# Perceiver block: the first batch's self projection moved into the last unit's slots 11 to 14, its normalisation and quantisation moved behind the loop

### What does this kernel compute?

```python
x = x + xattn(layernorm(x), ctx)      # 16 heads, softmax over 2048 keys, out projection
x = x + attn(layernorm(x))            # 4 local causal heads, 12 linear-attention heads,
                                      # then attn @ Wo + bo: the "self projection"
x = x + ffn(layernorm(x))             # rows and weight quantised to an FP6 grid in
                                      # blocks of 32 with a scale each, xd @ wd.T + bias
```

### What does the change do?

The self projection of the first batch, four chunks of the contraction, stood as two pairs in slots 113 and 115; now one chunk stands in each of slots 123 to 126, where a dummy stood. Slot 127 keeps its dummy. Of the 18 VectorE steps of the first batch's last layer (residual, layer norm, quantisation) 11 stood in slots 117 to 125 and 7 in the tail. Now steps 0 to 8 stand in the tail ahead of the second batch's self attention, and steps 9 to 17 behind it. The addition of the FFN bias, done by GpSimd before, becomes a matmul with the identity ahead of `ffn(0)`.

```diff
--- before.py
+++ after.py
@@ -92,7 +92,6 @@
 
 FIRST_QUANT = 5
 FFN_STEPS = FIRST_QUANT + QUANT_STEPS
-BIAS_STEP = 8
 
 
 ROWS_OUT = 68
@@ -110,15 +109,13 @@
 KV, KV_OUT = 104, 105
 LOC, LOC_OUT = 107, 108
 GLOB, GLOB_OUT = 110, 111
-SELF = (113, 115)
-
-FFN_AT = {0: 117, 1: 118, 2: 118, 3: 118, 4: 119}
-FFN_AT.update({n: 115 + n for n in range(5, 11)})
-FFN_IN_SLOTS = len(FFN_AT)
+
+SELF = range(123, 127)
+FFN_FIRST = 9
 
 ROWS_1 = (120, 124)
 CROSS_1 = (122, 126)
-KEEP_CLOCK = range(123, ALL_SLOTS)
+KEEP_CLOCK = range(127, ALL_SLOTS)
 QUERIES_MOVE, OUT_WEIGHT_LOAD = range(9, 9 + 3 * Q_COPIES, 3), 50
 
 TAIL_SIGNALS = (
@@ -482,13 +479,9 @@
             def ffn_power(b):
                 pool.wait_ge(rows_step[b], 4 - b)
                 power(b)
-                pool.wait_ge(done["rstd_tail"], 2 * b + 2)
+                pool.wait_ge(done["rstd_tail"], B + b + 1)
                 nc.gpsimd.tensor_scalar(rstd_scaled[:, b:b + 1], rstd[:, b:b + 1], 1.0 / FP6_MAX, None, ALU.mult
                                         ).then_inc(done["rstd_scaled"], 1)
-
-            def ffn_bias(b):
-                pool.wait_ge(rows_step[b], BIAS_STEP)
-                add_bias(2, b)
 
             pool.wait_ge(xn_ready, B)
             pool.wait_ge(rows_loaded, 16 * 3)
@@ -508,13 +501,10 @@
                 if LQK in slots:
                     pool.wait_ge(drained, W_DRAINED)
                     attn_ready(0)
-                if FFN_AT[3] in slots:
-                    ffn_power(0)
-                if FFN_AT[BIAS_STEP] in slots:
-                    ffn_bias(0)
             pool.wait_ge(mixed, B + QUARTERS - 1)
             attn_ready(1)
             norm_power(1)
+            ffn_power(0)
             ffn_power(1)
 
         @block.scalar
@@ -974,11 +964,13 @@
             def ffn(part, groups):
                 b, bank, cols = ffn_parts[part]
                 pe.wait_ge(done["quant_T_out"], b + 1)
+                if b == 0:
+                    nc.tensor.matmul(bank[:, cols], ident[:], bias_rows[:, 2, cols], start=True, stop=False)
                 for c in groups:
                     if b and c == C // 2:
                         pe.wait_ge(done["quant_T_late"], 1)
                     ins = nc.tensor.matmul(bank[:, cols], normT[:, b, c], wdT[:, c, cols],
-                                           start=c == 0, stop=c == C - 1)
+                                           start=c == 0 and b == 1, stop=c == C - 1)
                 if c == C - 1:
                     ins.then_inc(done["ffn_done"], 1)
 
@@ -1026,7 +1018,8 @@
                 if g == GLOB:
                     global_heads(0)
                 if g in SELF:
-                    self_proj(0, halves[SELF.index(g)])
+                    m = SELF.index(g)
+                    self_proj(0, range(m, m + 1))
                 if g in CROSS_1:
                     m = CROSS_1.index(g)
                     cross(1, range(m, m + 1))
@@ -1223,7 +1216,7 @@
                     variance(b, cross_bank[b][:]).then_inc(done["var_ready"], 1)
 
             def norm_rows(b):
-                dve.wait_ge(done["rstd_tail"], 2 * b + 1)
+                dve.wait_ge(done["rstd_tail"], b + 1)
                 normalise(b, cross_bank[b][:] if b else None).then_inc(done["norm_ready"], 1)
 
             def keep_rows():
@@ -1328,9 +1321,7 @@
             def final(part):
                 b, bank, cols = ffn_parts[part]
                 dve.wait_ge(done["ffn_done"], part + 1)
-                if b == 0:
-                    dve.wait_ge(done["bias_added"], B + 2)
-                else:
+                if b:
                     dve.wait_ge(done["rows_kept"], 2)
                 nc.vector.tensor_tensor(xt[:, b, cols], bank[:, cols], xt[:, b, cols], ALU.add
                                         ).then_inc(done["final"], 1)
@@ -1378,9 +1369,6 @@
                     soften_dots(0)
                 if g == KV_OUT:
                     kv_out(0)
-                for n in range(FFN_IN_SLOTS):
-                    if g == FFN_AT[n]:
-                        ffn_step(0, n)
 
             rows_1(C - 2)
             for t in range(UT):
@@ -1397,7 +1385,7 @@
             norm_rows(1)
             keep_rows()
             late_half(done["norm_T_half"], done["norm_T_late"])
-            for n in range(FFN_IN_SLOTS, FFN_STEPS):
+            for n in range(FFN_FIRST):
                 ffn_step(0, n)
             shift_global(1)
             gk_ready(1)
@@ -1405,6 +1393,8 @@
             soften_global(1)
             kv_out(1)
             soften_dots(1)
+            for n in range(FFN_FIRST, FFN_STEPS):
+                ffn_step(0, n)
             for n in range(1, FFN_STEPS):
                 ffn_step(1, n)
             late_half(done["quant_T_half"], done["quant_T_late"])
```

### What did one profiled run look like?

How to read it: one execution, slowest core, us unless ns; L and a number is a source line. 1 busy time by engine, 2 the same in 40 slices (tenths; PEclk the granted TensorE clock), 3 DMA queues, 4 the chain that set the end, 5 groups by cost and what they waited for, 6 DMA issues and landing times.

```text
span 365.9 us, 7702 instructions
## 1 busy us (share of the span) xinstructions
PE 353.8 (97%) x2737; PEld 282.6 (77%) x2737; DVE 237.9 (65%) x439; ACT 252.3 (69%) x1160; POOL 53.0 (14%) x61
## 2 busy tenths in 40 slices
PE   7899999999999999999999999989999999999895
PEld 7688788888888888888877887678888878655554
DVE  3887577765877687677663853563665536839484
ACT  4465488877887888778874887586897967923400
POOL 7002011121111111111111311001111101300000
PEclk9999999999999999999999999999999999999999
DMA  7993703464446446643636663572435342910001
GB/s 279 380 230 84 265 0 87 109 205 101 101 105 199 102 98 204 203 103 93 204 96 181 186 203 86 161 244 73 139 94 131 87 116 59 324 51 2 1 0 57
DMA packets 27926, 49.79 MB, mean 136 GB/s; under 512 B 4712, under 2 KB 8048, under 8 KB 26864
## 3 DMA queue, kind: packets, MB, share of 16 engines
q1 hardware_dynamic: 27872, 49.30, 46.3%
q10 hardware_dynamic: 16, 0.00, 0.0%
HBM read 23.60 MB, written 0.52 MB: 66 GB/s over the span
## 4 chain that ended last, share of the span: by engine, by line
PE 82%; DVE 7%; ACT 4%; issue 2%; SPq 2%; DMA 1%; POOL 0%; POOLq 0%; DVEq 0%; ACTq 0%
PE score L808 12%; PE att L815 8%; PE proj L727 7%; PE proj L739 7%; PE proj L737 7%; PE proj L738 7%; PE proj L728 7%; PE proj L729 7%; PE proj L718 4%; ACT ex L658 2%; PE score L782 2%; PE proj L752 2%; PE score L752 1%; DVE kS L1142 1%; PE proj L965 1%
## 5 line engine op out<-in xcount | busy, mean ns | idle before, releaser
L658 ACT ACTIVATE ex<-score,negmax 128x128 f32<-128x128 f32 x512 | 181.2, 379 | 45.6 <-DVE negmax L1346 44.7
L1346 DVE TENSOR_REDUCE negmax<-score 128x4 f32<-128x512 f32 x128 | 87.4, 686 | 62.1 <-PE score L808 61.8
L658 ACT ACTIVATION_READ_ACCUMULATOR ex<-score,negmax 128x1 f32 x512 | 111.3, 217 | 0.0
L460 POOL TENSOR_TENSOR vn<-v,rsums 128x512 f32<-128x512 f32 x31 | 36.0, 1162 | 234.7 <-DVE rsums L1357 234.7
L737 PE MATMUL proj<-wkv_hi,ctxT_hi 128*128 128x512 f32 (+1 forms) x144 | 53.4, 371 | 0.0
L739 PE MATMUL proj<-wkv_hi,ctxT_lo 128*128 128x512 f32 (+1 forms) x144 | 53.2, 369 | 0.0
L738 PE MATMUL proj<-wkv_lo,ctxT_hi 128*128 128x512 f32 (+1 forms) x144 | 53.1, 369 | 0.0
L727 PE MATMUL proj<-ctxT_hi,wkv_hi 128*128 128x512 f32 x128 | 50.8, 397 | 2.3 <-DVE kS L1142 1.2
L728 PE MATMUL proj<-ctxT_lo,wkv_hi 128*128 128x512 f32 x128 | 50.6, 396 | 0.0
L729 PE MATMUL proj<-ctxT_hi,wkv_lo 128*128 128x512 f32 x128 | 50.6, 395 | 0.0
L1151 DVE TENSOR_TENSOR v<-proj,bias_rows 128x512 f32<-128x512 f32 (+1 forms) x36 | 22.7, 631 | 21.6 <-PE proj L739 21.5
(11 more groups left out here) (248 smaller groups left out, 437.1 us busy)
## 6 DMA issues: line engine op xcount, KB each, us to landing
raw<-in_ctx SPq DMA_DIRECT2D x8, 1024.0 KB, 5.2
kS<-k_hi SPq DMA_DIRECT2D x120, 64.0 KB, 2.0
kS<-k_hi SPq DMA_DIRECT2D x60, 128.0 KB, 2.4
kS<-k_lo SPq DMA_DIRECT2D x58, 128.0 KB, 2.3
ex<-in_L_xattn_Wkv SPq DMA_DIRECT2D x2, 512.0 KB, 6.9
v<-in_L_xattn_Wq SPq DMA_DIRECT2D x1, 1024.0 KB, 9.7
ex<-in_L_xattn_Wkv SPq DMA_DIRECT2D x1, 1024.0 KB, 10.3
fw<-in_L_ffn_weight SPq DMA_DIRECT2D x1, 1024.0 KB, 8.0
```

What stands on the lines that cost most here:

```text
L460: nc.gpsimd.tensor_tensor(vn[:, q % 2].rearrange("p t (j d) -> p t j d", j=HG), v[:, u % 2, :, m * P:(m + 1) * P].rearrange("p t (j d) -> ...
L658: ins = nc.scalar.activation(ex[:, q % 2, t, j], score[t][:, j * TQ:(j + 1) * TQ], ACT.Exp, bias=negmax[:, t, j:j + 1], accum_out=sums[:, ...
L1346: nc.vector.tensor_reduce(negmax[:, t], score[t][:].rearrange("p (j q) -> p j q", j=HG), AX.X, ALU.max, negate=True).then_inc(maxed, 1)
```

### How fast was the old version?

| | us |
|---|---|
| median of three runs | 368.1 |
| the profiled execution's own time | 367.73 |
| its span | 365.9 |
| TensorE matmuls busy | 353.8 (97%) |
| ScalarE busy | 252.3 (69%) |
| VectorE busy | 237.9 (65%) |
| GpSimd busy | 53.0 (14%) |
| ScalarE busy in 315 to 320 us | 4.77 of 5.00 |
| granted TensorE clock | 1.00 of full in every stretch read |

### What was predicted before the run?

TensorE's matmuls were taken as the limit in slots 113 to 127. Self projection -3.64, late slots +1.7, VectorE's wait -0.2 and tail +0.45 gave -1.7 us, so 366.4 us; range 365.7 to 367.4.

### Did it help?

Faster: a run takes 0.74% less time than it did.

| | before | after |
|---|---|---|
| median, six runs each | 368.31 us | 365.5 us |
| lowest to highest | 367.75 to 368.86 | 365.13 to 366.15 |
| span of the profiled execution | 365.9 us | 363.5 us |
| TensorE matmuls busy | 353.8 us (97%) | 353.2 us (97%) |
| granted TensorE clock | 1.00 | 1.00 |

The ratio after to before is 0.9926, with a 95% interval of 0.9914 to 0.9938: 2.7 us less.

What follows compares the result with a forecast made beforehand.

Steps and rivals of the forecast that it cites:

- The self projection leaves slots 113 and 115: Slots 113 and 115: the first batch's self projection, 1.72 and 1.92 us on TensorE's chain, comes off, 3.64 us together.
- The chunks cost 1.7 us more than the dummies in slots 123 to 126: Slots 123 to 126: each chunk, about 0.86 us, replaces a dummy of 0.43 us, costing 4 x 0.43 = 1.7 us.
- No new wait for ScalarE: Slots 123 to 126: ScalarE, nearly full at 4.77 of 5 us, moves forward with the scores, adding no wait.
- VectorE's freedom is worth 0.2 us: Eleven fewer VectorE steps may shorten the 0.9 us wait before the second batch's first output projection; 0.2 us counted.
- The tail costs 0.45 us: Tail: quantisation steps spill 0.2 to 0.3 us, TensorE's transposes and bias matmul delay more; the larger delay counts, 0.45 us.
- the prediction's other side: ScalarE's exponentials hold the slots, nothing gained there, longer late slots and tail add: 369.3 us; chance of slower 0.05.

### Why the gain was larger than predicted

The main cause of the measured outcome: four dummies (filler matmuls, of together 1.9 us) went off TensorE's path in the late slots, and with them a wait of 0.91 us that VectorE's steps for the first batch had put on that path. The self projection itself was only carried to other slots. What the forecast had too small is the wait: it counted 0.2 us for it, and 1.05 us came. Putting the four dummies back into the kernel after raised its time from 0.9926 to 0.9976 of before, which is 1.8 us; taking VectorE's steps out of the slots alone, with all else as before, made the kernel 0.8 us faster (367.31 against 368.12 us) and removed the wait, and its profile was 1.05 us shorter from slot 111's scores to the tail (38.37 against 39.42 us).

- **The self projection leaves slots 113 and 115, -3.64 us.** Nearly right: the slots shortened by 3.44 us. The missing 0.2 us is the scores of slot 116, which now follow the mix and take 0.55 instead of 0.36 us. The 0.2 us had been counted with the self projection, but it belongs to whatever comes behind the mix. The Trainium skill, TensorEngine Tiling (Array Packing), section Key Properties, says that a change of the tiling mode drains TensorE; the trace agrees in so far as the groups behind the mix, whose tiles are 128 x 32, are 0.2 us longer than the same groups elsewhere (0.55 against 0.35 us for scores, 0.63 against 0.43 us for a dummy). That a drain is their reason is not shown.
- **The chunks cost 1.7 us more than the dummies in slots 123 to 126.** Right: 6.92 - 5.20 = 1.72 us.
- **No new wait for ScalarE.** Right for the kernel after, and for the reason given, that ScalarE's work moves forward with the scores. With the VectorE steps and the dummies out and the self projection left in slots 113 and 115, ScalarE's exponentials were on the chain and 0.5 us were lost (366.39 against 365.86 us, intervals overlapping; 0.7 to 1.1 us by the profiles). But the slack was read at the wrong place. The prediction looked at the last mixes, with over 2 us. Nearer is the output projection's second chunk in slot 126, whose input VectorE copies right behind the reciprocal that waits for ScalarE: in the kernel before that copy ended 0.5 us ahead of the chunk (317.29 and 317.82 us), after 2.25 us (313.52 and 315.77). With the dummies alone taken out, that chunk waited, and only 0.8 us came.
- **VectorE's freedom is worth 0.2 us.** This is the step that failed: the term was mis-sized, and measured 1.05 us. The 0.91 us wait had been read, and only a part of it was put down to VectorE, with no sum for the part. Of the 1.05 us, 0.91 are the wait and 0.15 the first matmul behind it, which took 0.95 instead of 1.10 us. Two things were behind the wait. Step 5, 0.67 us in slot 120, stood right ahead of the last value tile's eviction at 311.44 us, for which the output projection waits; with steps 5 to 10 each moved one slot on, the wait was 0.30 us. And steps 1 to 3 in slot 118 and the value eviction behind them held the maximum of slot 119 to 308.28 us although its scores ended at 307.37; in the kernel after, it ran 0.34 us behind its scores (304.55 after 304.21), not 0.91. ScalarE's exponentials follow that maximum, and VectorE stood 0.58 us for them ahead of step 5. This second part is read from the trace and not tested by itself. With all the steps out there was no wait in four profiles; in a second profile of the kernel after, where VectorE again stood for ScalarE there (0.81 us), 0.24 us were left.
- **The tail costs 0.45 us.** Too much: it cost 0.1 us. The nine last steps of the first batch were priced at 5.98 us from the soften step's end at 342.97, and would have spilled over by 0.2 to 0.3 us. They did not: the nine short steps ahead of the attention took less than the seven long ones, so that the attention's first maximum started 8.38 us after the tail's first statistics instead of 8.65, the soften step ended 0.2 us earlier by the same measure (14.91 instead of 15.09), and the nine late steps, 346.19 - 340.23 = 5.96 us, ended as the second batch's self projection did. On TensorE the first batch's transposes started 0.25 us later after the same point (20.85 instead of 20.60 us), not 0.4 to 0.5. They and the bias matmul, 348.55 - 347.59 = 0.96 us instead of the 0.87 counted, did take TensorE's 0.91 us of idle time. But the ten dummies behind them stand in the way by less than their modelled end at 356.47 says: the second batch's weights loaded at 356.19, 0.05 us after their input was ready.

The two errors, 0.85 us too little gain at the wait and 0.35 us too much loss in the tail, less the 0.2 us behind the mix, make the 1.0 us between -1.7 and -2.7. The 369.3 us of the prediction's other side were given without a sum: with nothing gained in slots 113 and 115 its own terms add to 368.1 + 1.7 - 0.2 + 0.45 = 370.05 us.

### What carries over to other kernels?

A wait that stands on the critical engine is to be followed back through the program order of the engine that ends it: here one 0.67 us instruction for another batch stood in front of a 0.42 us eviction, and TensorE paid 0.6 us for it. What a part is worth depends on which engine has slack: by the profiles the dummies' removal was worth 0.64 us alone, 0.62 us with VectorE's steps out, and 1.3 to 1.7 us once the self projection was moved too, which let ScalarE start earlier (by the measured times 0.8, 1.4 and 1.8 us, uncertain by 0.4 to 0.7 us each). Slack is to be read at the first instruction that waits for an engine, through every copy between them. And a filler costs its length only where the engine has nothing to wait for, so it is to be priced in the kernel as it will be.

### What did the runs show of the hardware that was not expected?

A VectorE instruction took 1.61 instead of 0.74 us, and another 0.90 instead of 0.41 us, when the shift of six steps by one slot put them beside GpSimd's additions; GpSimd's own bias addition took 1.73 us there and 1.27 us before. The kernel's time didn't fall, although a wait had shrunk by 0.6 us. Standing beside GpSimd is not enough: in the kernel before, the instruction that later took 0.90 us ran its 0.41 us at 317.20, while a GpSimd addition ran from 317.22; there the addition was the one that grew, 1.30 instead of 1.05 us. And the granted clock was 1.00 in the slots and the tail with and without the dummies of slots 123 to 126: for the clock those four were not needed.
